# A transformer block with top-1 routing on one core: the output bias goes into a small matmul, the normalised input gets two buffers, and the order of several VectorE, ScalarE and SyncE steps changes

## The edit

- `xn` becomes two buffers that alternate by sequence; `xnbo` and both DMAs that filled it go. Sorted tiles of `b` lie in the buffer that `xn(b)` does not use.
- `bo` (with `bv @ Wo`) is split into three float16 parts and enters the projection as one more matmul for each of the 64 row tiles, with a constant float16 stationary `rows16`.
- The last part of the input norm moves: aggregates, power and shift for `b+2` in the last two tiles of the MLP of `b`, and ScalarE's eight `xn` tiles in steps 1 to 8 in place of 5 to 12. `xn` transposes go one to a step (14 to 17) in place of two (14, 15).
- In steps 7, 10 and 15 VectorE makes the copy of `OB` to `oT` that ScalarE made.
- The MLP: score maxima stand ahead of `gelu_low` of the same unit, routing steps are placed at units 2 and 5, and the last tile's output is made in steps 2 and 3 of the next attention in place of step 1.
- SyncE loads the next `x` ahead of the sorted tiles in place of after the third of them, and sorted loads no longer wait for `xnbo_in` and `res_x`.

```diff
-    XN_AT = 5
+    XN_AT = 1
...
-    RES_AT = XN_AT + T
+    RES_AT = 18
...
-        xn = sb("xn", [P, T, D], F32)
-        xnbo = sb("xnbo", [P, T, D], F32)
+        xn2 = [sb(f"xn{i}", [P, T, D], F32) for i in range(2)]
+        bo3 = sb("bo3", [P, D], F16)
+        rows16 = sb("rows16", [P, P], F16)
...
+        def xn(b):
+            return xn2[b % 2]
+        def xs(b):
+            return xn2[(b + 1) % 2][:, 0:2 * RUN, :]
+        def ys(b):
+            return xn2[(b + 1) % 2][:, 2 * RUN:T, :]
...
@@ SyncE
-            def fill_bo(b):
-                sp.dma_start(xnbo[:, :, :], bc[:, 0:1, :].broadcast_to([P, T, D])).then_inc(bo_in.sem, 16)
...
                 if g == 0:
                     sp.wait_ge(scat.sem, scat.at(b, 16 * T))
-                    sp.wait_ge(xnbo_in.sem, xnbo_in.at(b, 16))
-                    sp.wait_ge(res_x.sem, res_x.at(b, 16))
+                    if b:
+                        sp.wait_ge(r1.sem, r1.at(b - 1, T))
...
             def sorted_tiles(b, x_next=True):
+                if x_next:
+                    load_x(b + 1)
                 load_sorted(b, 0)
...
-                    if i == 2 and x_next:
-                        load_x(b + 1)
...
@@ GpSimd
+            step(nc.gpsimd.memset(rows16[0:W, :], 2.0 / W))
+            step(nc.gpsimd.memset(rows16[W:P, :], 1.0 / W))
...
-            def residual_attn(b):
-                pool.wait_ge(bo_in.sem, bo_in.at(b, 16))
-                nc.gpsimd.dma_start(xnbo[:, :, :], xn[:, :, :], accum_op=ALU.add).then_inc(xnbo_in.sem, 16)
...
-                    if k == XN_AT - 2 and not last:
-                        rstd(b + 1, 0, ve0, rs0)
...
                 if not last:
-                    residual_attn(b + 1)
                     send(b + 1)
                 residual_mlp(b)
                 for t in range(T):
+                    if t == T - 1 and b < NB - 2:
+                        rstd(b + 2, 0, ve0, rs0)
                     rstd(b, 2, ve2, rs2, t)
...
-            residual_attn(0)
             pool.wait_ge(xs_fill.sem, 16)
             send(0)
             pool.wait_ge(prep.sem, N_PREP_D)
+            rstd(1, 0, ve0, rs0)
...
@@ VectorE
-                step(nc.vector.tensor_tensor(bc[:, 0], bc[:, 0], OB[1][:, 0:D], ALU.add))
+                step(nc.vector.tensor_tensor(BO, BO, OB[1][:, 0:D], ALU.add), True)
+                step(nc.vector.tensor_copy(bo3[:, :], BO), True)
+                for r in (slice(W // 2, W), slice(W, P)):
+                    step(nc.vector.tensor_tensor(BO[r], BO[r], bo3[r, :], ALU.subtract), True)
+                    step(nc.vector.tensor_copy(bo3[r, :], BO[r]), True)
+                r = slice(W, P)
+                step(nc.vector.tensor_tensor(BO[r], BO[r], bo3[r, :], ALU.subtract), True)
+                step(nc.vector.tensor_copy(bo3[r, :], BO[r]))
...
+            def heads_out(b, g, hf):
+                dve.wait_ge(pv.sem, pv.at(b, T * g + (5 if hf == 0 else T)))
+                nc.vector.tensor_copy(oT[:, g, hf * HALF:hf * HALF + HALF], OB[hf][:, :]).then_inc(oT_v.sem, 1)
...
-                nc.vector.tensor_tensor(n1[:, t, :], OB[t % 2][:, 0:D], xnbo[:, t, :], ALU.add).then_inc(r1.sem, 1)
+                nc.vector.tensor_tensor(n1[:, t, :], OB[t % 2][:, 0:D], xn(b)[:, t, :], ALU.add).then_inc(r1.sem, 1)
...
                 for u in range(2 * FC):
+                    if u in W1_STEPS and not last:
+                        maxima(b + 1, 2 + W1_STEPS.index(u))
                     gelu_low(b, u)
...
-                    if u == 1 and not last:
+                    if u == 2 and not last:
                         routing_tiles(b + 1)
-                    if u in W1_STEPS and not last:
-                        maxima(b + 1, 2 + W1_STEPS.index(u))
-                    if u == 2 and not last:
                         routing_positions(b + 1)
-                    if u == 3 and not last:
+                    if u == 5 and not last:
                         routing_experts(b + 1)
...
+                    if t == T - 2 and b < NB - 2:
+                        c1_stage(b + 2)
                     if last or t < T - 1:
-                        f_out(b, t)
+                        f_centre(b, t)
+                        f_add(b, t)
+                    if t == T - 1 and b < NB - 2:
+                        xn_shift(b + 2)
...
-                    if k == 1 and b:
-                        f_out(b - 1, T - 1)
-                    if k == XN_AT - 4 and not last:
-                        c1_stage(b + 1)
+                    if k == 2 and b:
+                        f_centre(b - 1, T - 1)
+                    if k == 3 and b:
+                        f_add(b - 1, T - 1)
+                    if k < LEAD and k >= LAG + 5 and (k - LAG) % T == 5:
+                        heads_out(b, (k - LAG) // T, 0)
+                    if LAG < k < LEAD and (k - LAG) % T == 0:
+                        heads_out(b, (k - LAG) // T - 1, 1)
...
-                    if XT_AT <= k < XT_AT + 2 and not last:
-                        for u in range(2 * (k - XT_AT), 2 * (k - XT_AT) + 2):
-                            xn_low(b + 1, u)
+                    if XT_AT <= k < XT_AT + 4 and not last:
+                        xn_low(b + 1, k - XT_AT)
...
@@ ScalarE
             def heads_out(b, g, hf):
+                if 2 * g + hf < 3:
+                    return
...
@@ TensorE
+                        nc.tensor.matmul(OB[t % 2][:, 0:D], rows16[:, :], bo3[:, :], start=True, stop=False)
                         for c in range(DC):
-                            mm = nc.tensor.matmul(OB[t % 2][:, 0:D], aT[:, t % 2, c, :], wo[:, c, :], start=(c == 0), stop=(c == DC - 1))
+                            mm = nc.tensor.matmul(OB[t % 2][:, 0:D], aT[:, t % 2, c, :], wo[:, c, :], start=False, stop=(c == DC - 1))
```

More of the change, by code:

```diff
@@ L67, in build @@
     SHARED = range(18, 31, 2)
-    XN_AT = 5
+    XN_AT = 1
     XT_AT = 14
     QK_AT = 17
-    RES_AT = XN_AT + T
-    assert RES_AT < XT_AT and XT_AT + 2 < QK_AT
+    RES_AT = 18
+    assert XN_AT + T <= XT_AT and XT_AT + 3 <= QK_AT and XN_AT + T <= RES_AT
     WIN = 3 * W
@@ L125, in build @@
         c1c = sb("c1c", [P, FC], F32)
-        bc = sb("bc", [P, 6, D], F32)
+        bc = sb("bc", [P, 4, D], F32)
         iota8 = sb("iota8", [P, E], F32)
@@ L224, in build @@
         y_in = count("y_in", 16 * T)
-        res_cp, res_x, bo_in, xnbo_in = (count(n, 16) for n in ("res_cp", "res_x", "bo_in", "xnbo_in"))
+        res_cp, res_x = (count(n, 16) for n in ("res_cp", "res_x"))
         xs_fill = count("xs_fill", 0)
@@ L236, in build @@
         masked_v = count("masked_v", len(SHARED))
-        oT_ev = count("oT_ev", 2 * G)
+        oT_v, oT_ev = count("oT_v", 3), count("oT_ev", 2 * G - 3)
         t1_ps, rc, att, t2_ps, aT_ev, wo_ps = (count(n, T) for n in ("t1_ps", "rc", "att", "t2_ps", "aT_ev", "wo_ps"))
@@ L254, in build @@
         SVG = wcols(1024, DC * (D + E)).rearrange("p (c d) -> p c d", c=DC)
+        BO, BV = wcols(1024 + DC * (D + E), D), wcols(T * D + D, D)
         SW = pool0[:, :, :, :].rearrange("p a c t -> p (a c t)").bitcast(F32)
@@ L257, in build @@
         SW2 = SW[:, DC * F:DC * F + FC * D].rearrange("p (c d) -> p c d", c=FC)
-        SEX = [t[:, :, :].rearrange("p t d -> p (t d)").rearrange("p (e d) -> p e d", e=E) for t in (res_r, xnbo)]
+        SEX = [t[:, :, :].rearrange("p t d -> p (t d)").rearrange("p (e d) -> p e d", e=E) for t in (res_r, xn2[1])]
         @block.sync
@@ L280, in load_weights_b @@
                     (cols[:, 0], g1_c), (cols[:, 1], b1_c), (c1c[:, :], c1_c),
-                    (bc[:, 0], bo.partition_broadcast(P)), (bc[:, 2], g2.partition_broadcast(P)),
-                    (bc[:, 4], g1_row.partition_broadcast(P)), (bc[:, 5], c2.partition_broadcast(P)),
+                    (BO, bo.partition_broadcast(P)), (bc[:, 0], g2.partition_broadcast(P)),
+                    (bc[:, 2], g1_row.partition_broadcast(P)), (bc[:, 3], c2.partition_broadcast(P)),
                     (rows, b1.partition_broadcast(P)),
@@ L406, in _ @@
             sp.wait_ge(prep.sem, N_PREP_EX)
-            fill_bo(0)
             sorted_tiles(0)
@@ L504, in residual_xn @@
                 pool.wait_ge(xn_rdy.sem, xn_rdy.at(b, T))
-                nc.gpsimd.dma_start(res_dram[b], xn[:, :, :], accum_op=ALU.add).then_inc(res_x.sem, 16)
+                nc.gpsimd.dma_start(res_dram[b], xn(b)[:, :, :], accum_op=ALU.add).then_inc(res_x.sem, 16)
             def residual_b2(b):
                 pool.wait_ge(res_x.sem, res_x.at(b, 16))
-                nc.gpsimd.dma_start(res_dram[b], bc[:, 3:4, :].broadcast_to([P, T, D]), accum_op=ALU.add).then_inc(res_st.sem, 16)
-            def residual_attn(b):
-                pool.wait_ge(bo_in.sem, bo_in.at(b, 16))
-                nc.gpsimd.dma_start(xnbo[:, :, :], xn[:, :, :], accum_op=ALU.add).then_inc(xnbo_in.sem, 16)
+                nc.gpsimd.dma_start(res_dram[b], bc[:, 1:2, :].broadcast_to([P, T, D]), accum_op=ALU.add).then_inc(res_st.sem, 16)
```

(64 more changed lines are left out.)

21 lines of the change are left out of this document (8 added, 13 removed).

## What the kernel has to compute

```python
xn  = layernorm(x)
q, k, v = xn @ Wq + bq, xn @ Wk + bk, xn @ Wv + bv       # 16 heads of 16, blocks of 64 rows
a   = sliding_window_attn(q, k, v) @ Wo + bo             # |i - j| <= 64, masked scores -1e9
h   = layer_norm(a + xn, g1, b1)
f   = gelu(h @ W1 + c1) @ W2 + c2                        # 1024 hidden units
attn_ref = layer_norm(f + h, g2, b2)
chosen   = argmax(xn @ gate_w.T)                         # one of 8 experts
ffn_ref  = xn + xn @ expert_w[chosen].T
out = x + attn_ref + ffn_ref
```

## The kernel as it stood

| | |
|---|---|
| Time, median of three | 1278.54 us |
| Profiled execution: its own time / its span | 1281.33 us / 1279.6 us |
| TensorE matmul (PE) busy | 1134.7 us, 89% |
| TensorE weight load (PEld) busy | 672.7 us, 53% |
| VectorE (DVE) busy | 897.7 us, 70% |
| ScalarE (ACT) busy | 727.8 us, 57% |
| GpSimd (POOL) busy | 678.9 us, 53% |
| granted TensorE clock, mean | 0.976 of full |

### Its profile

The page is one execution under the profiler, slowest core; times in us unless marked ns, Lnnn a source line. Parts: engine busy times, 40 slices in busy tenths (PEclk is TensorE's granted clock), DMA queues, the critical chain, the costliest instruction groups (busy, mean ns, idle before and its releaser), DMA issues.

```text
span 1279.6 us, 29771 instructions
## 1 busy us (share of the span) xinstructions
PE 1134.7 (89%) x11726; PEld 672.7 (53%) x11726; DVE 897.7 (70%) x2105; ACT 727.8 (57%) x1498; POOL 678.9 (53%) x856
## 2 busy tenths in 40 slices
PE   0536999999999999999999999999999999899887
PEld 0223436574547546474456646484456646485446
DVE  8664667776687766776687866787687866876445
ACT  1221776538573685538664585637664485726771
POOL 5411575618743475617744476617745377515951
PEclk9966999999999999999999999999999999999989
DMA  9495379234963369334873269334883259422110
GB/s 285 115 236 158 114 152 212 76 116 135 226 140 120 119 147 210 87 124 140 198 153 123 91 146 236 98 125 121 183 181 122 91 134 231 124 84 85 20 16 34
DMA packets 126217, 176.28 MB, mean 138 GB/s; under 512 B 11104, under 2 KB 95968, under 8 KB 122976
## 3 DMA queue, kind: packets, MB, share of 16 engines
q1 hardware_dynamic: 103168, 132.43, 36.1%
q0 software_dynamic: 22912, 41.95, 17.9%
HBM read 82.85 MB, written 85.07 MB: 131 GB/s over the span
## 4 chain that ended last, share of the span: by engine, by line
PE 50%; POOL 20%; ACT 9%; DVE 9%; issue 7%; DMA 4%; SPq 0%; POOLq 0%; DVEq 0%; ACTq 0%
PE bank L1346 7%; PE bank L1243 5%; POOL xs_dram L529 5%; PE bank L1143 4%; PE bank L1144 3%; PE bank L1146 3%; ACT pool L1026 3%; PE bank L1437 3%; PE bank L1433 3%; PE bank L1434 3%; POOL pool L519 3%; POOL pool L522 3%; PE bank L1211 2%; PE bank L1235 2%; POOL pool L494 2%
## 5 line engine op out<-in xcount | busy, mean ns | idle before, releaser
L1026 ACT ACTIVATE pool<-bank 128x512 f32<-128x512 f32 x512 | 280.6, 607 | 83.0 <-PE bank L1243 81.0
L748 DVE TENSOR_REDUCE m_sb<-bank 128x2 f32<-128x384 f32 x512 | 258.8, 550 | 62.9 <-PE bank L1251 60.3
L494 POOL TENSOR_SCALAR_AFFINE_SELECT pool<-pool 128x512 f32<-128x512 f32 x256 | 195.3, 764 | 113.1 <-ACT pool L1026 112.5
L433 POOL TENSOR_TENSOR rs<-ve,neghalf 128x1 f32<-128x1 f32 x64 | 36.7, 574 | 273.6 <-DVE ve L822 273.6
L1346 PE MATMUL bank<-pool,v_a 128*32 128x256 f32 (+2 forms) x2560 | 155.7, 335 | 11.5 <-POOL pool L499 8.7
L1016 ACT ACTIVATE xn<-bank 128x256 f32<-128x256 f32 x120 | 46.1, 384 | 186.5 <-PE bank L1146 170.7
L1243 PE MATMUL bank<-q_s,k_s 128*128 128x256 f16 (+1 forms) x1024 | 139.9, 275 | 8.0 <-ACT pool L1026 3.8
L1235 PE MATMUL bank<-k_s,q_s 48*64 48x192 f16 x2048 | 94.3, 260 | 42.7 <-DVE m_sb L748 36.3
L499 POOL TENSOR_SCALAR_AFFINE_SELECT pool<-pool 128x512 f32<-128x512 f32 x200 | 130.2, 651 | 0.0
L836 DVE TENSOR_TENSOR pool<-bank,pool 128x512 f16<-128x512 f32 x128 | 88.2, 689 | 48.7 <-ACT pool L1039 48.0
L1434 PE MATMUL bank<-w_l,pool 128*128 128x256 f16 x512 | 115.6, 273 | 0.0
(11 more groups left out here) (174 smaller groups left out, 2440.3 us busy)
## 6 DMA issues: line engine op xcount, KB each, us to landing
pair_dram<-pool SPq DMA_DIRECT2D x96, 256.0 KB, 6.0
xn<-xs_dram SPq DMA_DIRECT2D x40, 384.0 KB, 3.8
ys_dram<-xn SPq DMA_DIRECT2D x120, 128.0 KB, 1.8
q_s<-pair_dram SPq DMA_DIRECT2D x32, 384.0 KB, 8.3
k_s<-pair_dram SPq DMA_DIRECT2D x32, 384.0 KB, 8.6
x_sb<-in_L_attn_x SPq DMA_DIRECT2D x8, 1024.0 KB, 6.5
res_dram<-in_L_attn_x SPq DMA_DIRECT2D x8, 1024.0 KB, 7.4
res_dram<-xn POOLq DMA_DIRECT2D x8, 1024.0 KB, 8.4
```

The source lines that it names most:

```text
L494: nc.gpsimd.affine_select(out=p, in_=p, compare_op=ALU.is_ge, fill=0.0, base=0, pattern=[[0, 4], [1, 2 * W]], channel_multiplier=-1).then_ ...
L748: nc.vector.tensor_reduce(m_sb[:, 4 * g + par:4 * g + 4:2, t], max_bank(j, par)[:, 0:2 * WIN].rearrange("p (h c) -> p h c", h=2), AX.X, AL ...
L1026: nc.scalar.activation(prob[:, (k + 2) % 3, par::2, :], score_bank(k, par)[:, :].rearrange("p (h q) -> p h q", h=2), ACT.Exp, scale=EXP_SC ...
```

## On the chip

The edit cost 3.0% of the run time.

The changed kernel takes 1317.24 us (median of nine, 1311.26 to 1321.61) against 1278.56 us before: ratio 1.0295, interval 1.0277 to 1.0313, so 38.7 us slower. Its profiled execution took 1312.65 us over a span of 1310.9 us.

The account below looks back on a forecast made before the run. TensorE, idle only about 5% of a turn, was taken as the bound. Terms +7 + 2.5 - 10 - 6 - 6 gave about -12 us, less 2 us for copies that VectorE takes over: 1268.5 us, range 1256 to 1281 us.

Parts of the forecast that it names:

- the maxima ahead of gelu's low part: MLP: the order of maxima and gelu, together with the early x load, gives perhaps 0.8 us a turn, 6 us.
- the gap near the end of the first MLP stage: Near 533 us: the 1.2 us gap stays, because GpSimd's scatter and sixteen row operations end last and are not moved.
- Bias matmul: Projection: one added float16 matmul of 256 columns for each of 64 tiles costs about 0.9 us a turn, 7 us in all.
- Power of -0.5 out of the attention's head: Attention's head: the power no longer holds up GpSimd's mask work, saving 1.4 us in each of seven turns, 10 us.
- Prologue: Before the turns: six more VectorE operations cost 2.5 us; scatter without the bias DMA wait gains 3 us, x load 3 us.
- Early load of x: The x load no longer meets stores of sorted results; with the order of maxima and gelu, 0.8 us a turn, 6 us.
- The strongest way to be slower that I named: Steps 1 to 8: ScalarE becomes the limit, only added work counts, about 1287 us; slower by over 0.2% had chance 0.12.

## Afterwards

### Why the prediction was wrong

I forecast 1268.5 us, 10 us less than before, from shorter gaps at the heads of stages; it took 1317.2 us. The step that failed: I gave no cost to the move of the last tile's output, nor to the new waits of TensorE that the changed order brings.

**Main cause, not seen at all: SyncE's queue.** The change makes the last tile's output in steps 2 and 3 of the next attention in place of step 1. The output's store stands in SyncE's queue ahead of the transfer of the score maxima, which TensorE needs for its ninth step. The store left 7.2 us after the turn's start where it had left after 4.9 us, and TensorE then waited 21.0 us over seven turns (2 to 8) for the maxima, where it had waited 1.1 us; falls of the clock in and behind this wait come on top. With the output put back into step 1 and nothing else, the changed kernel took 1292.0 us, 25.2 us less. With only the store moved behind the maxima it took 1289.3 us, 28.0 of its 38.7 us of loss. The latter edit also takes the store away from in front of the maxima's transfer: from the issue of their write to that of their read back it took 1.4 us in place of 4.3 us. The delay alone is priced by the former. The prediction gave the move of this output no term, nor the order in which SyncE issues.

**The remaining loss: a gain that became one long wait.** I expected the maxima ahead of gelu's low part to give, with the earlier load, 0.8 us a turn, and the gap near the end of the first MLP stage to stay, because GpSimd's scatter and row operations end last there. The reorder gave more, 2.4 us of the stage (30.2 to 27.8 us). But GpSimd's row operations end as late as before, 32.5 us after that stage's start. TensorE is there sooner and waits 2.6 us in one piece, which was spread before. Where the clock holds, the two MLP stages together take 70.4 us with the new order and 70.2 to 70.4 us with the old one (the new one measured with the output back in step 1, the old one with the store moved), so nothing is gained; with a fall of the clock they take 71.9 us. Three edits, each to the kernel with the store moved (1289.3 us), show it. Twenty matmuls a turn put into that wait, whose results nobody reads, took 10.0 us off (1279.3 us), as the clock no longer fell. With VectorE's old order it took 1279.0 us, and with the first sorted tile's low part made ahead of the wait for GpSimd 1270.9 us, 0.7% less than before the change. That I read GpSimd as the limit there and still credited a faster TensorE with time was the contradiction in my sum.

**The clock.** I had no term for it. After an idle piece of about 2.6 us the granted clock stood at half, 1.2 GHz, for 3.4 us in six of seven turns, where the kernel before stays at 2.4 GHz from 129 to 1221 us. The second MLP stage took 44.1 to 44.2 us with such a stretch in turns 2 to 5. With the output put back into step 1 the same stages had the same idle time, no stretch, and took 42.6 us. So one costs 1.5 to 1.6 us, and the same wait doesn't always bring it. The Trainium skill (TensorE: Matmul & The Clock Gate, What's actually happening) says that the gate follows how busy the array has recently been and that activity releases it; this trace and the filled wait agree. The Trainium skill (TensorE: Matmul & The Clock Gate, Terms) puts the penalty of a time at half clock at half of that time, which gives an estimate of 1.7 us for 3.4 us; the 1.5 to 1.6 us here agree with it roughly.

**The terms one by one.**
- Bias matmul, expected 0.9 us a turn and 7 us in all: the projection grew from 20.0 to 20.5 us. With the matmul and the bias left out of the 1270.9 us kernel, the stage lost these 0.5 us and the kernel 1.3 us (to 1269.6 us), no more than the runs differ. The term was too high by about half. The stage was not wholly TensorE's, with 1.1 us idle in it before and 0.9 us after.
- Power of -0.5 out of the attention's head, expected 1.4 us a turn: the gap that I set it against lies at 428 to 434 us, and the power stood behind it on the chain, at 437.46 us. That gap stayed, 5.06 of 6 us busy before and after. In the six us behind it, at 434 to 440 us, TensorE was busy 5.58 us, and with the store moved it is busy 6.00 us at the same place. With the store moved the fifteenth step begins 21.2 us after the turn's start in place of 22.7, and the whole attention takes 55.1 us, 0.9 us less than before. Behind the fifteenth step comes a new wait of 0.7 us, of a q/k product for the low part of `xn`, whose transposes now go one to a step. How much of the gain is the power's is not shown; it went together with the norm tiles' and the copies' new places.
- Prologue, expected 3.5 us less in sum (3 and 3 us of gain, 2.5 us of VectorE work for six operations, of which there are seven): the first attention begins at 134.1 in place of 138.9 us. But its projection begins at 193.0, against 194.0 us, so 3.9 us went again. The chain shows where: the statistics and shift for the next sequence now stand ahead of the first turn, on VectorE and in GpSimd's queue in front of its first mask. TensorE waits 2.4 us there for one mask, and 3.4 us at half clock begin at 141.6 us.

```profile
133.40 2.63 DVE st L640 x8
...
136.05 0.65 DVE mv L651 x8
...
137.05 1.70 POOL rs L436
...
138.77 0.61 DVE nm L657
...
139.91 1.07 ACT pool L1052 x2
```

- Early load of x: ScalarE's copies of the sorted results waited 4.3 us for their stores over the whole kernel, where they had waited 15.6 us. That part held, though I can't give it a time of its own.
- The strongest way to be slower that I named, ScalarE as the new limit in steps 1 to 8, did not happen: with the store moved the ninth step begins 11.9 us after the turn's start, where it began after 12.9 us. That case was also mis-added: 7 and 2.5 us over 1278.5 us are 1288, not 1287 us.

With the store moved and the first low part ahead of the wait, two edits that the change does not contain, the kernel took 1270.9 us against 1268.5 us forecast. That is near partly by luck. In the profiled runs it is 10.8 us shorter than before: 6.2 us of this lie in turns 2 to 7, about where I looked for the gain, 4.2 us in the last turn, for which I had no term, and only 0.4 us in the prologue and the first turn together.

### What to carry to other kernels

Before moving an operation by a step or two, look who waits for it in every queue, the DMA-issuing one above all: an unimportant store at the head of an in-order queue holds whatever stands behind it, and here a store that left 2.3 us later in each turn cost 25 us over the kernel. When a stage is bounded by another engine's finish, as here by GpSimd's, speeding TensorE ahead of it saves nothing and can gather small gaps into one that costs the clock as well (1.5 to 1.6 us each time here). Take first what need not wait for the late engine out from behind that wait, as with the one low part here (18.3 us), and then shorten the stage.

### What the runs showed that was not expected

- One idle piece of some 2.6 us at the head of the second MLP stage was followed by 3.4 us at half clock in six of seven turns of the changed kernel, in turns 1, 3, 5 and 7 with only the store moved, and in turn 1 alone with only the output put back into step 1. The profiled run with the store moved (1284.4 us, mean granted clock 0.973) is the fastest of five; the others took 1288.1 to 1292.0 us at 0.967 to 0.969. Kernels with such stretches spread over 7.5 us, 8.9 us and, the changed one, 10.4 us from run to run. Those whose profiled run has none in these stages spread over 1.5 to 5.7 us; the kernel before, one of them, over 5.5 us.
- Adding 140 matmuls to the kernel with the store moved made it 10.0 us faster.
- The order that is faster by itself (27.8 against 30.2 us for the first MLP stage) made the kernel with the store moved 10.3 us slower than the old order did (1289.3 against 1279.0 us), until the low part was taken out from behind the wait.
